# Cross attention of a six-stage transformer kernel: scores formed twice instead of turning P, and P times V in four column groups

### What does this kernel compute?

```python
v = einsum('nshd,ed->nshe', values.reshape(N, S, 16, 16), Wv)   # N = 8, S = 256
k = einsum('nshd,ed->nshe', keys.reshape(N, S, 16, 16), Wk)
q = einsum('nshd,ed->nshe', query.reshape(N, S, 16, 16), Wq)
energy = einsum('nqhd,nkhd->nhqk', q, k)
attn = softmax(energy / sqrt(256), axis=-1)
out = einsum('nhqk,nkhd->nqhd', attn, v).reshape(N, S, 256) @ Wo.T + bo
x = layernorm(x + out)
```

### What was edited?

P is no longer turned. The scores are formed twice. The first time they stand as before, queries on the partitions, and VectorE takes only the negated maxima from them. The maxima of four heads are turned with two transposes and added to a spare row of q, against a row of ones in k, so that the second product, with keys on the partitions, already holds score minus maximum. ScalarE takes one exponential of 512 columns per head from it and writes P turned. P times V then has V as the weights (256 keys in two halves, 32 columns a head, of which the upper 16 are ones and give the row sums) and 256 columns of P moving; the four heads of a group write to partitions 0, 32, 64 and 96 of one PSUM bank. The result stands turned, is copied out, transposed back, and divided by the row sums in two halves of eight heads. Heads are taken in pairs, and the two matmuls of a pair alternate between two groups of 32 partitions and two PSUM banks. The loop over batches is written out, x and the context have more buffers, and the bias of the output comes in through a matmul of one row.

```diff
+XH = 16
+XG = XH // 4
+PAIRS_B = XH // 2
...
+        kT = m.sb("kT", [P, XG, S])
+        qT = m.sb("qT", [P, XG, S])
+        qm = m.sb("qm", [P, XG, S])
+        v = m.sb("v", [P, ST, XH, XP])
+        neg_max = m.sb("neg_max", [P, 2, ST, P])
+        pT = m.sb("pT", [P, 8, ST, S])
+        o_raw = m.sb("o_raw", [P, XG, S])
+        psS = [m.ps(f"psS{n}", [P, ST, S]) for n in range(2)]
+        psT = [m.ps(f"psT{n}", [P, ST, S]) for n in range(2)]
+        psO = m.ps("psO", [P, 512])
+        psM = m.ps("psM", [P, 512])
+        psA = m.ps("psA", [P, 2, S])
+        psB = m.ps("psB", [P, ST, S])
...
+        def head(h):
+            row = h % 4 * XP
+            return slice(row, row + XP)
...
             @block.tensor
             def _(pe):
...
+                def project_qk(g, b):
+                    if g == 0:
+                        pe.wait_ge(*ctx_loaded[b % 2].at(16, b // 2))
+                        pe.wait_ge(*xT_kept.at(1, b))
+                        if b >= 1:
+                            pe.wait_ge(*v_kept.at(1, b - 1))
+                    else:
+                        pe.wait_ge(*qk_kept.at(g, b))
+                    pe.matmul(psA[:, 0, :], wqk[:, 1, g % 2, :], ctxT[:, b % 2, g // 2, :], start=True, stop=True)
+                    pe.matmul(psA[:, 1, :], wqk[:, 0, g % 2, :], xT[:, b % 2, g // 2, :], start=True, stop=True).then_inc(
+                        qk_projected.sem, 1)
+                def project_v(b):
+                    pe.wait_ge(*qk_kept.at(XG, b))
+                    for t in range(ST):
+                        for f in range(DT):
+                            last = pe.matmul(psA[:, t, f * P:(f + 1) * P], ctxT[:, b % 2, f, t * P:(t + 1) * P], wv[:],
+                                             start=True, stop=True)
+                    last.then_inc(v_projected.sem, 1)
+                def scores(p, b):
+                    h = 2 * p
+                    if p % 2 == 0:
+                        pe.wait_ge(*qk_kept.at(p // 2 + 1, b))
+                    if b or p:
+                        pe.wait_ge(*max_ready.at(h, b))
+                    g = p // 2
+                    for qt in range(ST):
+                        for n in range(2):
+                            rows = head(h + n)
+                            last = pe.matmul(psS[n][:, qt, :], qT[rows, g, qt * P:(qt + 1) * P], kT[rows, g, :],
+                                             start=True, stop=True)
+                            if qt == ST - 1:
+                                last.then_inc(scored.sem, 1)
+                def turn_max(g, b):
+                    pe.wait_ge(*max_ready.at(4 * g + 4, b))
+                    if b or g:
+                        pe.wait_ge(*qm_ready.at(g, b))
+                    for qt in range(ST):
+                        last = pe.transpose(psM[:, qt * P:(qt + 1) * P], neg_max[:, g % 2, qt, :], ident[:])
+                    last.then_inc(m_turned.sem, 1)
+                def scores_turned(p, b):
+                    h, g = 2 * p, p // 2
+                    if p % 2 == 0:
+                        pe.wait_ge(*qm_ready.at(g + 1, b))
+                    if b or p:
+                        pe.wait_ge(*exp_done.at(h, b))
+                    for kt in range(ST):
+                        for n in range(2):
+                            rows = head(h + n)
+                            last = pe.matmul(psT[n][:, kt, :], kT[rows, g, kt * P:(kt + 1) * P], qm[rows, g, :],
+                                             start=True, stop=True)
+                            if kt == ST - 1:
+                                last.then_inc(t_scored.sem, 1)
+                def weigh(g, b):
+                    if g == 0:
+                        pe.wait_ge(*v_kept.at(1, b))
+                    pe.wait_ge(*exp_done.at(4 * g + 4, b))
+                    if b or g:
+                        pe.wait_ge(*raw_kept.at(g, b))
+                    for kt in range(ST):
+                        for j in range(4):
+                            last = pe.matmul(psO[j * XP:(j + 1) * XP, 0:S], v[:, kt, 4 * g + j, :],
+                                             pT[:, g % 2 * 4 + j, kt, :], start=(kt == 0), stop=(kt == ST - 1))
+                    last.then_inc(weighed.sem, 1)
+                def turn_raw(half, b):
+                    pe.wait_ge(*raw_kept.at(2 * half + 2, b))
+                    if half:
+                        pe.wait_ge(*xT_kept.at(1, b + 2) if b + 2 < B else o_ready.at(1, b))
+                    elif b:
+                        pe.wait_ge(*summed.at(1, b - 1))
+                    for qt in range(ST):
+                        for c in range(2):
+                            last = pe.transpose(psB[:, qt, c * P:(c + 1) * P],
+                                                o_raw[:, 2 * half + c, qt * P:(qt + 1) * P], ident[:])
+                    last.then_inc(raw_turned.sem, 1)
...
+                def project_out(b):
+                    pe.wait_ge(*oT_kept.at(1, b))
+                    for qt in range(ST):
+                        for f in range(DT):
+                            pe.matmul(psB[:, qt, :], oT[:, f, qt * P:(qt + 1) * P], wo[:, f, :], start=(f == 0), stop=False)
+                        last = pe.matmul(psB[:, qt, :], ones[:], bo[:], start=False, stop=True)
+                    last.then_inc(projected_out.sem, 1)
+                def step(k, b):
+                    now, before = b < B, b >= 1
+                    if k >= 3 and now:
+                        scores_turned(k - 3, b)
+                    if k < 3 and before:
+                        scores_turned(k + 5, b - 1)
+                    if k in (2, 4, 6) and now:
+                        turn_max(k // 2 - 1, b)
+                    if k == 0 and before:
+                        turn_max(3, b - 1)
+                    if k == 7 and now:
+                        weigh(0, b)
+                    if k in (1, 3, 5) and before:
+                        weigh((k + 1) // 2, b - 1)
+                    if k in (0, 2, 4) and now:
+                        project_qk(k // 2 + 1, b)
+                    if k == 6 and b + 1 < B:
+                        project_qk(0, b + 1)
+                    if k == 5 and now:
+                        project_v(b)
+                    if k == 0 and 2 <= b:
+                        project_out(b - 2)
+                    if k == 2 and before:
+                        turn_raw(0, b - 1)
+                    if k == 4 and b + 1 < B:
+                        turn_x(b + 1)
+                    if k == 6 and before:
+                        turn_raw(1, b - 1)
+                    if k == 7 and before:
+                        turn_out(b - 1)
+                    if k < 7 and now:
+                        scores(k + 1, b)
+                    if k == 7 and b + 1 < B:
+                        scores(0, b + 1)
                 pe.wait_ge(*const_in.at(16 * (3 + 3 * (P // XD))))
+                pe.wait_ge(*setup.at(1))
                 turn_x(0)
+                project_qk(0, 0)
+                scores(0, 0)
+                for b in range(B + 1):
+                    for k in range(PAIRS_B):
+                        step(k, b)
+                project_out(B - 1)
             @block.scalar
             def _(act):
...
+                def keep_qk(g, b):
+                    act.wait_ge(*qk_projected.at(g + 1, b))
+                    act.activation(kT[:, g, :], psA[:, 0, :], ACT.Identity, bias=unit[:])
+                    act.activation(qT[:, g, :], psA[:, 1, :], ACT.Copy, scale=D ** -0.5).then_inc(qk_kept.sem, 1)
+                def keep_v(b):
+                    act.wait_ge(*v_projected.at(1, b))
+                    act.activation(v[:, :, :, 0:XD], psA[:].rearrange("p t (h d) -> p t h d", d=XD), ACT.Copy).then_inc(
+                        v_kept.sem, 1)
+                def exps(p, b):
+                    g = p // 2
+                    if p % 2 == 0 and (b or g >= 2):
+                        act.wait_ge(*weighed.at(g - 1, b))
+                    for n in range(2):
+                        h = 2 * p + n
+                        act.wait_ge(*t_scored.at(h + 1, b))
+                        act.activation(pT[:, g % 2 * 4 + h % 4], psT[n][:], ACT.Exp).then_inc(exp_done.sem, 1)
+                def keep_raw(g, b):
+                    act.wait_ge(*weighed.at(g + 1, b))
+                    act.activation(o_raw[:, g, :], psO[:, 0:S], ACT.Copy).then_inc(raw_kept.sem, 1)
...
             @block.vector
             def _(dve):
+                def maxima(p, b):
+                    g = p // 2
+                    for n in range(2):
+                        h = 2 * p + n
+                        dve.wait_ge(*scored.at(h + 1, b))
+                        col = h % 4 * XP + XD
+                        dve.tensor_reduce(neg_max[:, g % 2, :, col], psS[n][:], AX, ALU.max, negate=True).then_inc(
+                            max_ready.sem, 1)
+                def shift(g, b):
```

(219 more changed lines are left out.)

31 lines of the change are left out of this document (5 added, 26 removed).

### What does the profiler show before the change?

The page is one execution under the profiler, slowest core; times in us unless marked ns, Lnnn a source line. Parts: engine busy times, 40 slices in busy tenths (PEclk is TensorE's granted clock), DMA queues, the critical chain, the costliest instruction groups (busy, mean ns, idle before and its releaser), DMA issues. The chain is left out here.

```text
span 7237.0 us, 96472 instructions
## 1 busy us (share of the span) xinstructions
PE 6023.7 (83%) x33664; PEld 4932.7 (68%) x33664; DVE 3710.2 (51%) x7349; ACT 2258.4 (31%) x5329; POOL 491.7 (7%) x292
## 2 busy tenths in 40 slices
PE   7774655549998775688799999999999999968998
PEld 6663544437776554577577777777777777757887
DVE  8887999971222544323344444444444444445555
ACT  5552434323332000000233333333333333312221
POOL 2332232320000000000000000000000000000000
PEclk8886777775555777656799999999999999988999
DMA  0000000000001000000100010001000100010000
GB/s 23 24 26 20 6 3 3 4 6 15 12 14 34 8 7 14 11 7 3 56 6 6 6 41 6 6 6 41 6 6 6 41 6 6 6 36 30 23 23 29
DMA packets 123062, 113.59 MB, mean 16 GB/s; under 512 B 17524, under 2 KB 114853, under 8 KB 122855
## 3 DMA queue, kind: packets, MB, share of 16 engines
q1 hardware_dynamic: 122982, 112.59, 5.0%
HBM read 91.57 MB, written 20.97 MB: 16 GB/s over the span
## 5 line engine op out<-in xcount | busy, mean ns | idle before, releaser
L302 ACT ACTIVATE dec_prob<-dec_logit,dec_neg_max 128x256 f32<-128x256 f32 x1024 | 511.7, 500 | 1448.2 <-DVE dec_neg_max L348 1448.2
L344 DVE TENSOR_TENSOR dec_logit<-dec_psS,dec_bias 128x512 f32<-128x512 f32 x512 | 354.2, 692 | 467.5 <-PE dec_psS L241 461.6
L241 PE MATMUL dec_psS<-dec_kT,dec_qT 64*128 64x256 f32 x2048 | 579.1, 404 | 0.0
L267 PE MATMUL dec_psO<-dec_v,dec_pT 128*128 128x64 f32 x4096 | 559.8, 285 | 0.0
L267 PEld LDWEIGHTS dec_psO<-dec_v,dec_pT 128*128 128x128 f32 x4096 | 537.5, 206 | 5.7
L790 PE MATMUL ssm_psSum<-ssm_state,ssm_ident 128*128 128x256 f32 x1024 | 285.9, 448 | 211.8 <-POOL ssm_state L926 211.8
L241 PEld LDWEIGHTS dec_psS<-dec_kT,dec_qT 64*128 64x128 f32 x2048 | 343.1, 186 | 160.2 <-issue 120.3
L790 PEld LDWEIGHTS ssm_psSum<-ssm_state,ssm_ident 128*128 128x128 f32 x1024 | 233.2, 231 | 264.3 <-POOL ssm_state L926 222.8
L252 PE MATMUL dec_psT<-dec_ident,dec_prob 128*128 128x128 f32 x2048 | 342.4, 290 | 75.6 <-ACT dec_prob L302 65.8
L252 PEld LDWEIGHTS dec_psT<-dec_ident,dec_prob 128*128 128x128 f32 x2048 | 216.8, 142 | 246.9 <-ACT dec_prob L302 131.0
L464 PE MATMUL bias_psX<-bias_dT,bias_select 128*128 (+1 forms) x1024 | 281.7, 423 | 114.4 <-DMA bias_mask<-bias_mask_in 114.4
(11 more groups left out here) (456 smaller groups left out, 12292.5 us busy)
## 6 DMA issues: line engine op xcount, KB each, us to landing
m_w_raw<-m_w_in SPq DMA_DIRECT2D x28, 512.0 KB, 4.1
distance_bias<-bias_bo SPq DMA_DIRECT2D x64, 128.0 KB, 1.9
dec_ctxT<-ctxT_in SPq DMA_DIRECT2D x32, 256.0 KB, 2.6
dec_bias<-distance_bias SPq DMA_DIRECT2D x32, 256.0 KB, 2.9
dec_wf<-dec_wf_in SPq DMA_DIRECT2D x8, 1024.0 KB
dec_wk<-dec_wk_in SPq DMA_DIRECT2D x4, 1024.0 KB, 4.9
dec_wq<-dec_wq_in SPq DMA_DIRECT2D x4, 1024.0 KB, 6.9
dec_wv<-dec_wv_in SPq DMA_DIRECT2D x4, 1024.0 KB, 9.0
```

Of the source, the lines that this page charges most:

```text
L241: last = pe.matmul(self.psS[h % 2][:, qt, :], self.qT[row:row + self.depth, g % 2, mt, qt * P:(qt + 1) * P], self.kT[row:row + self.depth, ...
L267: last = pe.matmul(self.psO[g % 2][:, qt, columns], self.pT[:, h % 2, kt, qt * P:(qt + 1) * P], self.v[:, g % 2, kt, columns], start=(kt = ...
L302: last = act.activation(self.prob[:, h % 2, qt, :], source[:, qt, :], ACT.Exp, bias=self.neg_max[:, h % 2, qt:qt + 1], accum_out=self.row_ ...
L344: dve.tensor_tensor(self.logit[:, h % 2], self.psS[h % 2][:], bias, ALU.add).then_inc(self.bias_added.sem, 1)
```

### How fast was the old version?

| | us |
|---|---|
| median of 3 runs | 7241.08 |
| span of the profiled execution | 7237.0 |
| TensorE matmuls busy in the span | 6023.7 |
| VectorE busy | 3710.2 |
| ScalarE busy | 2258.4 |
| cross attention, first DMA to the first DMA of the next stage | 1614.8 to 2328.7, 713.9 |
| of it, matmuls busy | 673.8 |
| of it, VectorE busy | 152.3 |
| of it, ScalarE busy | 225.9 |

### What was predicted before the run?

TensorE was taken to bound the cross attention: about 50 us a batch, with start and drain some 450 us for the stage, 265 less, giving 6975 us. The range was 6870 to 7220 us.

### Faster or slower?

Change in run time: -5.5%.

The changed kernel takes 6825.41 us (median of 4 runs, 6812.46 to 6896.3) against 7243.43 us before (median of 4 runs, 7202.68 to 7326.92; the three runs of 7241.08 us are among them). The ratio is 0.945, with a 95% interval of 0.9407 to 0.9493.

What follows compares the result with a forecast made beforehand.

Steps and rivals of the forecast that it cites:

- the count of the slots: Cross attention on TensorE: 5 slots for 8 in the scores, 9 for 16 in P times V, 60 us a batch.
- the forecast 450: Length of the cross attention: about 50 us a batch, with start and drain some 450 us, 265 less than before.
- the 50 us added for start and drain: Start and drain of the cross attention, counted in its some 450 us beside about 50 us a batch.
- the clock would rise for most of each batch: Cross attention: denser work lifts the clock from 0.50 in most of each batch; TensorE then needs 41 to 50 us.
- the other engines allow it: Cross attention: 16 maxima and 16 exponentials take 11 and 10 us a batch, under 25 us each with the rest.
- VectorE's output chain: Cross attention: this chain holds up the maxima once a batch, some 3 us.
- one after another at the low clock: Cross attention without overlap at 0.50: 99 us a batch against 79, plus some 5 us, so slower; 7430 us.
- 7190 us for overlap at the low clock: Whole kernel's time if cross-attention matmuls overlap but the clock stays at 0.50: about 7190 us.
- 14 us a batch less (19 less 5): Cross attention with overlap, same clock: 19 us a batch less, minus 5 us for turning maxima and raw outputs.

### Why was the prediction right in its direction and too small?

The kernel went from 7243.43 to 6825.41 us because the cross attention, which TensorE bounds, went from 713.9 to 286.9 us. The main cause is that several heads are now in TensorE's array at the same time: in the scores on different groups of 32 rows, in P times V in different groups of 32 columns. With the scores of all heads put back on the same 32 rows, where they run one after another, the changed kernel took 7196.23 us, so 371 of the 418 us are lost. The heads side by side do two things: they raise TensorE's clock, and they take less time at a given clock.

**The first way: the clock.** In the kernel before the matmuls were busy 20.00 of 20 us and the granted clock was 0.50, the lower of its two levels (1.2 GHz). In the changed kernel it is 1.00 (2.4 GHz) in the middle of the stage. Two runs show what this is worth. In the kernel before, with scores formed over all 128 partitions instead of 32 and nothing else changed, the clock went from 0.53 to 0.89 and the stage from 713.9 to 458.5 us, 255 us less. In the changed kernel, with the scores of all heads on the same 32 partitions, so that they came one after another, the clock fell to 0.56 and the stage took 644.6 us; on 128 partitions, also one after another, it took 381.1 us at a clock of 0.95, 264 us less. So the clock, counted first, is about 260 of the 427 us, and in the changed kernel it is the overlap of the row groups that raised it: without it, on 32 rows, the kernel gained 47 us of 418. Counted last the clock is worth less: TensorE's 240.5 busy us at a mean clock of 0.87 would be some 418 us at 0.50, an estimate, so at most about 180 us. Which of the two ways is the larger thus depends on the order in which they are counted.

In two stretches with matmuls busy for 20.00 of 20 us the clock was 0.50 with scores on 32 rows (the kernel before) and 1.00 with scores and P times V on the whole array (the changed kernel with both overlaps taken away). The Trainium skill, page "TensorE: Matmul & The Clock Gate", Part 1, says that the block which grants the clock goes by how busy TensorE has recently been. Busy time as these traces count it does not tell the two stretches apart.

**The second way: the overlap itself.** At the high clock for nearly all of the stage (0.96 and 0.89), the changed kernel with scores on all 128 partitions and P times V on all 128 columns, where nothing overlaps, took 6983.78 us, about what the kernel before with scores on 128 partitions took, 6993.87. So the new way to compute the attention is worth next to nothing by itself there: in the stage TensorE's matmuls are busy for 30 us more (420.6 against 390.6) and TensorE is without them for 37 us less (30.9 against 67.9). With the overlap it took 6825.41 us, 158 less. Taken away alone, the overlap of row groups cost 89 us and that of column groups 53.

**The step that failed: the count of the slots.** The prediction gave each half-matmul a slot of about 0.5 us at the low clock, and reckoned that the two halves of one float32 matmul hold up the next head: 5 slots for the eight half-matmuls of a pair's scores, 9 for the 16 of P times V. That gave 60 us a batch for both sets of scores and P times V at the low clock, 30 at the high one. In the trace the halves do not hold up another head, and the second set of scores, on the other two row groups, starts among the first. In a short step at the high clock 16 half-matmuls of two pairs took 1.09 us and 16 of P times V 1.00 us, about half of what 10 and 9 slots come to there. Over the whole stage they keep TensorE busy for 114.05 and 38.35 us, 19 us a batch, where the slots at the stage's mean clock would have come to 60 x 0.50 / 0.87, some 34 us, an estimate. These 15 us in each of eight batches are about 120 of the 163 us by which the stage came out below the forecast 450. With the second set put on the same two row groups as the first the kernel took 6865.38 us, so the overlap across sets, which the prediction did not count, is about 40 us of it. The other 40 or so are not traced one by one; one term among them is the 50 us added for start and drain, where TensorE is without work for 24 us ahead of its first and behind its last matmul.

**What held.** That the clock would rise for most of each batch (0.87 over the stage), which the prediction took from two stretches of one trace, 0.50 with scores on 32 rows and 0.97 in the decoder with 64; that the other engines allow it (VectorE is busy 139.6 and ScalarE 114.7 of 286.9 us); and that VectorE's output chain holds up TensorE once in a batch (1.8 us, less than the 3 us expected). That one after another at the low clock the new form is slower was not run as such: with the scores on one row group it took 7196.23 us, 47 less than before, but P times V still overlapped there. The prediction's 7190 us for overlap at the low clock does not follow from its own sum, 14 us a batch less (19 less 5), which gives about 7130, and no run bears on either.

**Left open.** What the overlap alone would gain was not run: no kernel here had the overlap of four row groups and stayed at the low clock through the stage. At the start of the stage the changed kernel has both for a while. Before its clock rises, 8 half-matmuls of a pair go from 1636.82 to 1638.83 us and 16 of two pairs from 1652.25 to 1654.29, 2.0 us each, where the kernel before took as long for four; so they overlap at the lower level too:

```profile
1636.82 2.08 PE L1248 MATMUL xat_psS<-xat_kT,xat_qT 32*128 32x256 f32 x8 [0.84 <-ACT xat_qT L1370]
1638.83 1.22 PE L1226 MATMUL xat_psA<-xat_ctxT,xat_wqk 128*128 128x256 f32 x2
...
1652.25 0.80 PE L1248 MATMUL xat_psS<-xat_kT,xat_qT 32*128 32x256 f32 x2 [1.44 <-DVE xat_neg_max L1430]
1652.28 0.80 PE L1270 MATMUL xat_psT<-xat_qm,xat_kT 32*128 32x256 f32 x2
...
1654.29 0.69 PE L1258 MATMUL xat_psM<-xat_ident,xat_neg_max 128*128 128x128 f32 x2
```

Open too is whether it is the number of rows that went with the clock or what stands in them: in every run here more rows in use also held more values other than zero, and none filled the further rows with zeros.

### What carries over to other kernels?

Where a stage shows TensorE always busy at a granted clock of 0.50, look at how many rows its matmuls use before cutting instructions: here the same instructions on more rows took 255 us off a stage of 714 (as an experiment: it sums four heads, so it is no remedy). Heads on 32 partitions paid here when they stood next to each other in TensorE's order on different row groups; put all four groups next to each other, also from different steps of the algorithm. The row groups wrote to different PSUM banks, and no run tried one bank for them; the four column groups overlapped though they wrote to one. A rewriting that costs more matmuls can be free if they overlap, so count the slots by what can be in the array at once, and price both levels of the clock. Take the mean over the stage and not a short step: 16 half-matmuls took 1.09 us in one and 1.8 on the mean.

### What did the runs show of the hardware?

Matmuls on four groups of 32 rows took 1.09 us for 16 half-matmuls at the high clock, where the same number on all rows took 3.55 us, 3.3 times as long; in four groups of 32 columns 16 took 1.00 us against 3.56, 3.6 times. Over the stage it was 114.05 against 236.44 us and 38.35 against 118.93 us, 2.1 and 3.1 times, with the clock at 0.87 against 0.95 and 0.93 (below, P times V of the run on 128 columns).

```profile
1615.40:1961.20 345.80, 118.93 (x512) 0.93 0.07 20
```

Both halves of a float32 matmul overlap with those of other heads, and matmuls of the second set start between those of the first, though they stand behind them in the order (starts at 1771.74 of the first, 1771.76 of the second, 1772.06 of the first, 1772.08 of the second).

The Trainium skill, page "TensorE: Matmul & The Clock Gate", Part 3 ("Packing small matmuls"), states 3.07 times for four row tiles and 2.38 for three column tiles. The short step here is near the first, with 3.3 for four row groups; three column groups were not run, four gave 3.6.

The granted clock went with the rows in use: in the kernel before 0.53 over the stage with scores on 32 rows, 0.89 with as many instructions of scores on 128. In the changed kernel it was 0.56 with all scores on one group of 32 rows, 0.84 with two groups at a time, 0.87 with four and 0.95 on all 128 rows. The prediction had expected the rise, and had put it at 215 us (7190 less 6975); the runs give about 260 counted first and at most 180 counted last.
